# A two-layer transformer block on eight cores: a reordered prologue, attention weights and values in float32, and the last three expert ranks' input products in float32

## The chip, the cores and the metric

One Trainium2 chip, all 8 of its cores. Each core runs the same program on its own two of the 16 batch entries (NT = 2, 128 tokens of 256 numbers each); no core waits for another. The metric is device time in microseconds of the slowest core. A profiled execution also has a span, from its first to its last instruction.

Engines are named as the profile names them: PE (TensorE, matrix products; PEld is its weight load), DVE (VectorE), ACT (ScalarE), POOL (GpSimd), SP (SyncE, which only issues transfers here). Each reads its own queue of instructions in order and meets the others at semaphores.

## The reference

```python
x = x + tanh(g_xattn[0]) * L0_xattn(layernorm(x), ctx, ...)   # prologue: a gated product with W_in, context added by a decaying scan
x = x + tanh(g_ffn[0])   * L0_ffn(layernorm(x), ...)          # routed feed-forward, 8 experts, top 2
x = x + tanh(g_xattn[1]) * L1_xattn(layernorm(x), ctx, ...)   # cross attention, 16 heads of 64, with a null key
x = x + tanh(g_ffn[1])   * L1_ffn(layernorm(x), ...)          # latent attention, 16 heads of 8, then a gated feed-forward

def L0_ffn(x, Wg, bg, W0, b0, W1, b1, W2, b2):
    top_vals, top_idx = top_k(x @ Wg + bg, 2)
    w = softmax(top_vals)
    combine = sum(one_hot(top_idx, 8) * w[..., None], axis=-2)
    h = einsum('td,edh->eth', x, W0) + b0        # 256 -> 1024
    g = silu(einsum('td,edh->eth', x, W1) + b1)
    y = einsum('eth,ehd->etd', h * g, W2) + b2   # 1024 -> 256
    return einsum('te,etd->td', combine, y)

def L1_xattn(x, context, Wq, Wkv, null_kv, Wout, ln_scale, ln_bias):
    q = heads(x @ Wq) * 64 ** -0.5
    k, v = split(context @ Wkv)                  # 512 -> 2 x 1024, the null key and value put ahead
    out = softmax(q k^T) v
    return layernorm(out @ Wout) * ln_scale + ln_bias
```

L1_ffn projects to 16 latent heads (8 numbers each for query, key and value), does softmax attention, projects out, and applies a top-2 gated feed-forward of 8 experts to that.

## The kernel before

**Products in two halves.** PE runs bfloat16. A float32 number is split into a high part (the upper 16 bits of weights, read in place, or a rounded copy of activations) and a low part (what is left, rounded to bfloat16). A product is then three passes, high by high, high by low and low by high (`PASSES`). Making the low parts of weights is `W.low`, at L217: on DVE one instruction of 128x2048, on POOL four pieces of 128x512. `on_vector` says who makes which. Weight chunks of 128x2048 float32 lie in a ring of 8 slots (`Stream`): four for keys and values, 24 for the routed experts (three a rank), then Wq, Wout and eight for the dense feed-forward. PE's products take the raw weights (`g_ws_raw`) and their lows (`g_ws_lows`) from there.

**The order** of each engine's work is written out by hand in one block an engine at the end of the kernel; the order of calls there is the order in the queue.

**Prologue.** PE turns tokens, context and weights (float32 products with an identity), fans out small rows, and runs the float32 products with W_in (`dp.products`, L395 and L397). DVE then makes the residual (L492), the statistics (L611) and the normalised tokens z (L617), which PE turns (L630) for the router's logits (L840). DVE takes from them the top two experts of each token, L846 to L852, PE counts them (L859 to L864), and DVE computes ranks and row indices (L873 to L882). POOL issues indirect gathers of expert weights with these indices (L195). Each token group of rank r (the experts sorted by load, capacities 256, 256, 170, 128, 102, 86, 74, 64) is gathered with a product of a placement matrix (L1014), copied by ACT and DVE in halves (L1021, L1026). Beside that PE makes the keys (L546) and values (L558) of the context; each is copied as a high half by ACT (L566, L575) and a low half by DVE (L570, L580).

**Routed feed-forward.** 22 groups of hidden tiles: four for each of ranks 0 to 2, two for each of ranks 3 to 7. `up` (L1094) makes the two input products of a group, `down` (L1116) the output product of the one before. Weight columns are read with a stride of 8, `m:HID0:self.TILES`. DVE makes the lows of the two input chunks of every rank, between groups, POOL those of the output chunk.

**Cross attention.** Scores (L1486, L1489) are turned, ACT takes their exponential twice, once as a bfloat16 high half and once as float32 in place, and DVE subtracts for the low half (L1618). PE then sums each head's row with columns of ones (L1501) and multiplies by the values (L1508), in three passes. One of four banks has its high half copied by DVE (`ON_VECTOR`). Outputs are turned (L1519) and projected with Wout (L1530).

**Latent attention.** After a norm (L617, L630) come projections (L1814, L1823), scores (L1839), the maxima of DVE (L1936, L1940), turned scores (L1854, L1856), exponentials (L1910, L1911), low halves (L1948), values (L1867), the output product (L1887). Its constants and weights are split by POOL beside the routed part (L1766, L1768).

**Keep-clock.** `S.keep_clock(pe, bank, n)` issues n matmuls of 512 columns whose result nobody reads (L144), so that PE has work where it would wait.

## Time and profile before

| | before |
|---|---|
| median of 3 runs | 310.05 us (308.8 to 326.94) |
| profiled execution, its own time | 308.04 us |
| its span (slowest core, core 1) | 306.0 us |
| spans of the eight cores | 298.2 to 306.0 us |
| stages of core 1: prologue / routed / cross / latent / dense | 0-59 / 59-181 / 181-222 / 222-255 / 255-306 us |

All times are in microseconds from the first instruction of the core unless marked ns. L217 is line 217 of the kernel. In a row of the timeline a run of like instructions is one row, `x8` of them, its time from the first start to the last end; the brackets hold the idle time ahead of it on its engine and what ended it. Matmuls overlap, so the time of one is best read from the start of one row to that of the next. A float32 call of PE is two instructions in these counts. The clock of PE has two levels, and a stretch's clock is given as a share of the higher.

### The profile page before, as it was taken

The numbers are of one execution on the slowest core, as the hardware profiler recorded it, in microseconds if no ns is written. First come the engines' busy times: TensorE is split into PE (matmuls) and PEld (weight loads), VectorE is DVE, ScalarE is ACT, GpSimd is POOL, SyncE is SP. The second block draws the span as 40 slices with busy tenths as digits, with TensorE's granted clock in tenths as the row PEclk, the third lists the DMA queues.
The fourth block names the chain that finished last, engine by engine and source line by source line (L and its number), as shares of the span: only waits on it lengthen the run. The fifth ranks groups of instructions, "written<-read, shape, count | busy, mean of one in ns | idle before, by whom it ended". The sixth has DMA issues, their size and how long they took to land.

```text
span 306.0 us, 6510 instructions; the slowest of 8 cores (298.2 to 306.0 us)
## 1 busy us (share of the span) xinstructions
PE 264.0 (86%) x2717; PEld 211.3 (69%) x2717; DVE 195.7 (64%) x384; ACT 116.9 (38%) x268; POOL 156.7 (51%) x171
## 2 busy tenths in 40 slices
PE   3898689597995999999989969889969479999992
PEld 2676544386894886789989937676737357888882
DVE  4598780869589266567998444886665872744442
ACT  2715030234252152344443344193133465653550
POOL 3364397199389363437997960133999940000000
PEclk9958959889798799999999999999989756999999
DMA  6993196096183066369868799900040000000001
GB/s 165 315 270 80 40 306 206 4 346 201 39 255 120 0 235 182 148 222 317 268 232 313 238 277 272 311 28 1 2 137 2 0 2 2 0 2 0 2 0 35
DMA packets 15122, 42.64 MB, mean 139 GB/s; under 512 B 1838, under 2 KB 8934, under 8 KB 11510
## 3 DMA queue, kind: packets, MB, share of 16 engines
q0 software_dynamic: 3456, 25.17, 25.2%
q1 hardware_dynamic: 11340, 16.93, 18.6%
q8 instruction: 21, 0.34, 0.5%
q10 hardware_dynamic: 298, 0.14, 0.2%
q14 instruction: 7, 0.06, 0.1%
HBM read 41.97 MB, written 0.26 MB: 138 GB/s over the span
## 4 chain that ended last, share of the span: by engine, by line
PE 69%; DVE 19%; issue 5%; ACT 5%; POOL 1%; DVEq 0%; POOLq 0%
PE banks L1094 17%; PE banks L1116 11%; PE banks L1246 7%; PE banks L1260 7%; PE banks L558 3%; PE banks L546 2%; DVE g_ws_lows L217 2%; PE banks L1814 2%; PE banks L1149 2%; PE banks L1530 2%; PE banks L1437 2%; PE banks L144 2%; DVE g_la_mx L1936 2%; DVE g_n_z L617 1%; DVE g_xa_pt L1618 1%
## 5 line engine op out<-in xcount | busy, mean ns | idle before, releaser
L217 POOL TENSOR_TENSOR g_ws_lows<-g_ws_raw 128x512 bf16<-128x512 f32 x80 | 87.1, 1123 | 11.2 <-DMA g_ws_raw<-in_L_xattn_Wkv 8.9
L195 POOL DMA_INDIRECT g_ws_raw<-in_L_ffn_W,g_ws_idx x24 | 33.1, 1378 | 48.9 <-PE banks L1094 27.5
L1094 PE MATMUL banks<-e_ztr,g_ws_raw 128*128 128x256 bf16 (+6 forms) x512 | 48.9, 248 | 3.3 <-DVE g_kv_v L580 3.3
L217 DVE TENSOR_TENSOR g_ws_lows<-g_ws_raw 128x2048 bf16<-128x2048 f32 x18 | 51.3, 2853 | 0.0
L1094 PEld LDWEIGHTS banks<-e_ztr,g_ws_raw 128*128 128x128 bf16 x512 | 43.4, 157 | 5.6 <-issue 3.7
L1185 DVE SCALAR_TENSOR_TENSOR banks<-banks,g_eb_col,g_e_acted 128x256 f32<-128x256 f32 (+6 forms) x64 | 19.6, 365 | 29.1 <-PE banks L1094 29.1
L1160 ACT ACTIVATE g_e_acted<-banks,g_eb_col 128x256 f32<-128x256 f32 (+6 forms) x64 | 19.7, 380 | 47.4 <-PE banks L1094 47.4
L1116 PE MATMUL banks<-g_ws_raw,g_e_hg 128*128 128x256 bf16 (+5 forms) x176 | 27.5, 284 | 3.7 <-DVE g_e_hg L1191 2.4
L1094 PE MATMUL banks<-e_ztr,g_ws_lows 128*128 128x256 bf16 (+6 forms) x256 | 27.3, 244 | 0.0
L1284 DVE TENSOR_TENSOR g_e_hg<-banks,g_e_hg 128x512 bf16<-128x512 f32 x16 | 11.1, 691 | 21.6 <-ACT g_e_hg L1279 21.6
L1116 PEld LDWEIGHTS banks<-g_ws_raw,g_e_hg 128*128 128x128 bf16 (+5 forms) x176 | 17.7, 106 | 10.0 <-DVE g_e_hg L1191 2.7
L1094 PEld LDWEIGHTS banks<-e_ztr,g_ws_lows 128*128 128x128 bf16 x256 | 22.7, 155 | 0.5
L1260 PE MATMUL banks<-g_ws_raw,g_e_hg 128*128 128x256 bf16 x128 | 22.3, 275 | 0.0
L1246 PE MATMUL banks<-g_sh_zt,g_ws_raw 128*128 128x256 bf16 x128 | 19.8, 279 | 0.0
L1275 ACT ACTIVATE banks<-banks,g_eb_col 128x256 f32<-128x256 f32 x32 | 13.0, 444 | 17.0 <-PE banks L1246 17.0
L1165 ACT ACTIVATE g_e_hg<-banks 128x512 bf16<-128x512 f32 (+5 forms) x22 | 11.3, 514 | 20.8 <-DVE banks L1185 20.6
L1260 PE MATMUL banks<-g_ws_lows,g_e_hg 128*128 128x256 bf16 x64 | 17.3, 270 | 0.0
L144 PE MATMUL banks<-g_sh_ones 128*128 128x512 bf16 x56 | 16.0, 419 | 0.0
L1116 PE MATMUL banks<-g_ws_lows,g_e_hg 128*128 128x256 bf16 (+4 forms) x88 | 15.0, 281 | 0.0
L1191 DVE TENSOR_TENSOR g_e_hg<-banks,g_e_hg 128x512 bf16<-128x512 f32 (+5 forms) x22 | 12.8, 580 | 3.1 <-ACT g_e_hg L1165 3.1
L138 ACT ACT_TABLE_LOAD x10 | 12.8, 1283 | 3.4 <-issue 3.2
L1246 PEld LDWEIGHTS banks<-g_sh_zt,g_ws_raw 128*128 128x128 bf16 x128 | 12.6, 100 | 2.1 <-DVE g_e_hg L1284 0.3
(334 smaller groups left out, 482.6 us busy)
## 6 DMA issues: line engine op xcount, KB each, us to landing
g_ws_raw<-in_L_ffn_w SPq DMA_DIRECT2D x16, 512.0 KB, 9.1
g_ws_raw<-in_L_xattn_Wkv SPq DMA_DIRECT2D x4, 1024.0 KB, 13.2
g_ws_raw<-in_L_xattn_Wq SPq DMA_DIRECT2D x1, 1024.0 KB, 7.5
g_ws_raw<-in_L_xattn_Wout SPq DMA_DIRECT2D x1, 1024.0 KB, 9.8
dp_ctx<-in_ctx SPq DMA_DIRECT2D x1, 512.0 KB, 5.4
g_ws_raw<-in_L_ffn_W,g_ws_idx POOLq DMA_INDIRECT x24, 8.7
g_sh_x<-in_x SPq DMA_DIRECT2D x1, 256.0 KB, 2.8
dp_win<-in_L_xattn_W_in SPq DMA_DIRECT2D x1, 256.0 KB, 6.2
```

The lines of the kernel that those rows point to most:

```text
L138: act.activation(self.table[:, self.tables:self.tables + 1], self.ones[:, 0:1], func)
L144: pe.matmul(self.ps[:, bank, :], self.ones[:, 0:P], self.ones[:, :], start=True, stop=True)
L195: pool.indirect_dma_start(out=self.raw[:, i % self.SLOTS, :], out_offset=None, in_=self.tables[which], in_offset=bass.IndirectOffsetOnAxis ...
L217: eng.tensor_tensor(self.lows[:, i % self.SLOTS, cols], self.raw[:, i % self.SLOTS, cols], self.tops(i)[:, cols], ALU.subtract).then_inc(s ...
L1094: mm = pe.matmul(self.S.ps[:, bank, i * cap:(i + 1) * cap], self.stream.part(chunk, wp, KD)[:, k, m:HID0:self.TILES], self.ztr[:, r % 2, a ...
L1116: mm = pe.matmul(self.S.ps[0:rows, self.YB[r % 2], st * D:(st + 1) * D], self.hg[:, n % self.SLOTS, ap, at:at + rows], self.stream.part(ch ...
L1160: act.activation(self.acted[:, n % 2, cols], self.S.ps[:, self.GB[n % 2], cols], ACT.Silu, bias=bias).then_inc(self.s_act, 1)
L1185: dve.scalar_tensor_tensor(out=bank[:, cols], in0=bank[:, cols], scalar=bias, in1=self.acted[:, n % 2, cols], op0=ALU.add, op1=ALU.mult).t ...
L1191: dve.tensor_tensor(self.hg[:, n % self.SLOTS, 1, cols], self.S.ps[:, self.UB[n % 2], cols], self.hg[:, n % self.SLOTS, 0, cols], ALU.subt ...
L1246: mm = pe.matmul(self.product_bank(n)[:, i * T:(i + 1) * T], self.in_weights(e, wp)[:, k, m * P:m * P + P], self.S.zt[:, ap, k, :], start= ...
L1260: mm = pe.matmul(self.S.ps[:, self.YB[e % 2], b * D:(b + 1) * D], self.hg[:, n % self.SLOTS, ap, i * T + b * P:i * T + (b + 1) * P], self. ...
L1275: act.activation(src, src, ACT.Gelu, bias=self.bcol[:, 0, col:col + 1]).then_inc(self.s_prod, 1)
```

## The change

- **Prologue order.** PE: `fan` comes ahead of the turns, the keep-clock block of 4 ahead of the products goes and the block of 2 stands there, and the wait for the scaled weights comes after the first product. DVE makes the picks ahead of the scaled weights. ACT does the gates ahead of the copies. The lows of key chunks 2 and 3 go from DVE to POOL, which first waits until z is made. The bias rows are split by ACT and DVE, no longer by POOL. Keys, values and biases are interleaved in another order on PE, and the router's weights come earlier on DVE.
- **Values of the context** are copied once by ACT, as float32, with a column of ones beside each head's 64; DVE makes no low half.
- **Cross and latent attention.** The exponentials are written once, as float32; their low halves are gone; the row sum is the 65th column of the value product (9th in latent attention, as before), a float32 product in place of three bfloat16 passes. Outputs are normalised by halves. Keep-clock matmuls stand in other places.
- **Ranks 5, 6 and 7** (`WHOLE_RANK = 5`) have their tokens and input weights multiplied as float32, with no lows. Their tokens are placed from both halves into one float32 sum.
- **Lows of gathered input weights** are laid out tile by tile, so PE reads them contiguously.
- **POOL's order.** One dense low ahead of the null values, the second after the divisions, then a wait for the latent norm's z before the others. Twelve keep-clock matmuls in place of six ahead of `n2.turn`.

The diff, cut to what is spoken of:

```diff
@@ -170,12 +172,16 @@
         self.s_gathered = [c.sem(f"gathered{i}") for i in range(self.SLOTS)]
         self.s_lowp, self.s_lowv, self.s_used = (c.sem(n) for n in ("lowp", "lowv", "used"))
+    def whole(self, i):
+        return self.FFN0 + 3 * WHOLE_RANK <= i < self.Q and (i - self.FFN0) % 3 != 2
     def on_vector(self, i):
         if i < self.FFN0:
...
+    def by_tile(self, t):
+        return t.rearrange("p (k j m) -> p k m j", k=KD, m=HID0 // P)
+    def low_tile(self, i, k, m):
+        return self.lows[:, i % self.SLOTS, k * HID0 + m * P:k * HID0 + (m + 1) * P]
     def low(self, eng, i):
         self.landed(eng, i)
+        if self.gathers(i) and (i - self.FFN0) % 3 != 2:
+            eng.tensor_tensor(self.lows[:, i % self.SLOTS, :].rearrange("p (k m j) -> p k m j", k=KD, m=HID0 // P),
+                              self.by_tile(self.raw[:, i % self.SLOTS, :]), self.by_tile(self.tops(i)), ALU.subtract).then_inc(self.s_lowv, 1)
+            return
         pieces = 1 if self.on_vector(i) else self.PIECES
         for n in range(pieces):
...
@@ -393,6 +413,8 @@
         for b in range(NT):
             out = self.S.ps[:, self.PRODB, b * D:(b + 1) * D]
             pe.matmul(out, self.pick[:, b, :], self.cg[:, b, :], start=True, stop=False)
+            if b == 0:
+                self.by_dve.wait(pe, "wTs")
             for k in range(KD):
                 mm = pe.matmul(out, self.zT[:, b, k * P:k * P + P], self.winT[:, k, :], start=False, stop=(k == KD - 1))
         mm.then_inc(self.by_pe.sem, 1)
...
-        for a in range(2):
-            for k in range(KD):
+        joined = r >= WHOLE_RANK
+        for k in range(KD):
+            for a in range(2):
                 for b in range(NT):
                     mm = pe.matmul(self.part_of_dispatch(r, a, k), self.zs[:, b, a, k:D:KD], self.place[:, b, self.slots(r)],
-                                   start=(b == 0), stop=(b == NT - 1))
+                                   start=(b == 0 and not (joined and a)), stop=(b == NT - 1 and not (joined and a == 0)))
         mm.then_inc(self.s_disp, 1)
+    def tokens_of(self, r):
+        tokens = self.ztr[:, r % 2, :]
+        return tokens.bitcast(F32) if r >= WHOLE_RANK else tokens
...
@@ -1067,6 +1094,11 @@
             copy = act.activation(self.pt[0:rows, r % 2, st, :], self.S.ps[0:rows, self.DB, st * T:(st + 1) * T], ACT.Copy)
         copy.then_inc(self.s_pt, 1)
+    def in_weights(self, r, chunk, wp, k, m):
+        if r >= WHOLE_RANK:
+            return self.stream.words(chunk)[:, k, m:HID0:self.TILES]
+        return self.stream.low_tile(chunk, k, m) if wp == 1 else self.stream.part(chunk, 0, KD)[:, k, m:HID0:self.TILES]
     def up(self, pe, n):
         r, ms = self.groups[n]
...
@@ -1091,9 +1124,9 @@
                 for i, m in enumerate(ms):
                     for k in range(KD):
                         at = (2 * ap + k) * cap
-                        mm = pe.matmul(self.S.ps[:, bank, i * cap:(i + 1) * cap], self.stream.part(chunk, wp, KD)[:, k, m:HID0:self.TILES],
-                                       self.ztr[:, r % 2, at:at + cap], start=(i == 0 and j == 0 and k == 0),
-                                       stop=(j == 2 and k == KD - 1), skip_group_check=True)
+                        mm = pe.matmul(self.S.ps[:, bank, i * cap:(i + 1) * cap], self.in_weights(r, chunk, wp, k, m),
+                                       self.tokens_of(r)[:, at:at + cap], start=(i == 0 and j == 0 and k == 0),
+                                       stop=(j == len(passes) - 1 and k == KD - 1), skip_group_check=True)
                         if (n, which, j, i, k) == (0, 0, 0, 0, 0):
...
-        pe.wait_ge(self.s_tl, 4 * b + 2 * half + 2)
-        if half == 1:
-            for m in range(MI):
-                for p in range(2):
-                    for ap in range(2):
-                        at = p * MI + m
-                        mm = pe.matmul(self.S.ps[:, 4 * b + 2, at:at + 1], self.pt[:, b, ap, 2 * (m // 4) + p, (m % 4) * P:(m % 4 + 1) * P],
-                                       self.S.ones[:, 0:1], start=(ap == 0), stop=(ap == 1))
-            mm.then_inc(self.s_pv, 1)
-        for m in range(4 * half, 4 * half + 4):
-            for p in range(2):
+        pe.wait_ge(self.s_ex, 4 * b + 2 * half + 2)
+        for p in range(2):
+            for m in range(4 * half, 4 * half + 4):
                 h = 2 * m + p
-                for n, (wp, ap) in enumerate(PASSES):
-                    mm = pe.matmul(self.S.ps[:, 4 * b + half, (h % 8) * XDH:(h % 8 + 1) * XDH],
-                                   self.pt[:, b, ap, 2 * half + p, (m % 4) * P:(m % 4 + 1) * P],
-                                   self.kv.v[:, wp, b, h * XDH:(h + 1) * XDH], start=(n == 0), stop=(n == 2))
+                mm = pe.matmul(self.S.ps[:, 4 * b + h // 4, (h % 4) * (XDH + 1):(h % 4 + 1) * (XDH + 1)],
+                               self.pt[:, b, 2 * half + p, (m % 4) * P:(m % 4 + 1) * P], self.kv.v[:, b, h, :], start=True, stop=True)
         mm.then_inc(self.s_pv, 1)
     def turn_outputs(self, pe, b):
...
@@ -1858,14 +1878,12 @@
     def values(self, pe, b, half):
-        pe.wait_ge(self.s_vlo, 1)
         for i in (2 * half, 2 * half + 1):
-            pe.wait_ge(self.s_tl, 4 * b + i + 1)
+            pe.wait_ge(self.s_ex, 4 * b + i + 1)
             for g in range(LG):
                 h = 4 * g + i
-                for n, (wp, ap) in enumerate(PASSES):
-                    mm = pe.matmul(self.S.ps[:, 4 * b, h * self.VW:(h + 1) * self.VW], self.cross.pt[:, b, ap, i, g * P:(g + 1) * P],
-                                   self.v[:, wp, b, h, :], start=(n == 0), stop=(n == 2))
+                mm = pe.matmul(self.S.ps[:, 4 * b, h * self.VW:(h + 1) * self.VW], self.cross.pt[:, b, i, g * P:(g + 1) * P],
+                               self.v[:, b, h, :], start=True, stop=True)
         if half == 1:
...
@@ -2035,7 +2038,9 @@
             gate1.consts(pool)
             W.low(pool, 0)
             W.low(pool, 1)
-            biases.split(pool, W.lows[:, 7, :])
+            n0.normalised(pool)
+            W.low(pool, 2)
+            W.low(pool, 3)
             pool.wait_ge(router.s_idx, 1)
             low = lambda n: W.low(pool, Stream.FFN0 + n)
             for n in range(4):
@@ -2071,12 +2076,15 @@
             low(23)
             W.low(pool, Stream.Q)
             W.low(pool, Stream.OUT)
+            W.low(pool, Stream.FFN1)
             for b in range(NT):
                 cross.null_values(pool, b)
             for b in range(NT):
                 for half in range(2 if b < NT - 1 else 1):
                     cross.divide_on_pool(pool, b, half)
-            for i in range(Stream.FFN1, Stream.N):
+            W.low(pool, Stream.FFN1 + 1)
+            n2.split(pool)
+            for i in range(Stream.FFN1 + 2, Stream.N):
                 W.low(pool, i)
         @block.scalar
...
@@ -2172,33 +2183,36 @@
             dp.count_hits(pe)
             dp.fan_scales(pe)
             dp.sum_steps(pe)
+            dp.fan(pe, router)
+            dp.turn_tokens(pe)
+            dp.turn_weights(pe)
+            kv.turn(pe)
             S.keep_clock(pe, 7, 2)
-            dp.turn_tokens(pe)
-            kv.turn(pe)
-            dp.turn_weights(pe)
-            dp.fan(pe, router)
-            S.keep_clock(pe, 7, 4)
             dp.products(pe)
             kv.keys(pe, 0, low=False)
             kv.keys(pe, 1, low=False)
             n0.turn(pe)
             kv.keys(pe, 0, low=True)
             router.logits(pe, turned_whole, n0.s_hi)
+            kv.keys(pe, 1, low=True)
             kv.keys(pe, 2, low=False)
-            kv.keys(pe, 1, low=True)
             router.count(pe)
             kv.keys(pe, 3, low=False)
             kv.keys(pe, 2, low=True)
+            kv.values(pe, 0, low=False)
             kv.keys(pe, 3, low=True)
+            kv.values(pe, 0, low=True)
             biases.turn(pe, GB7, router)
-            for q in range(3):
-                kv.values(pe, q)
+            kv.values(pe, 1, low=False)
+            kv.values(pe, 1, low=True)
             pe.wait_ge(biases.s_cols, 2)
             ffn0.dispatch(pe, 0)
-            kv.values(pe, 3)
+            for q in (2, 3):
+                kv.values(pe, q, low=False)
+                kv.values(pe, q, low=True)
             for n in range(N0 + LAG + 1):
                 if n < 2:
-                    pe.wait_ge(kv.s_vlo, 3 + n)
+                    pe.wait_ge(kv.s_v, 3 + n)
                 if LAG <= n < N0 + LAG:
                     ffn0.down(pe, n - LAG)
                 if n < N0:
@@ -2230,35 +2244,34 @@
                 cross.scores(pe, 1, half)
             cross.turn_maxima(pe, 0)
             S.keep_clock(pe, 0, 2)
-            cross.turned_scores(pe, 0, 0)
+            for half in range(2):
+                cross.turned_scores(pe, 0, half)
+            cross.values(pe, 0, 0)
             cross.turn_maxima(pe, 1)
-            cross.turned_scores(pe, 0, 1)
-            cross.turned_scores(pe, 1, 0)
-            cross.values(pe, 0, 0)
-            cross.turned_scores(pe, 1, 1)
             cross.values(pe, 0, 1)
-            cross.values(pe, 1, 0)
...
-            S.keep_clock(pe, 3, 7)
-            cross.values(pe, 1, 1)
+            for half in range(2):
+                cross.turned_scores(pe, 1, half)
             cross.turn_outputs(pe, 0)
-            S.keep_clock(pe, 7, 3)
+            for half in range(2):
+                cross.values(pe, 1, half)
             cross.project(pe, 0)
             cross.turn_outputs(pe, 1)
-            S.keep_clock(pe, 1, 4)
+            S.keep_clock(pe, 6, 4)
             cross.project(pe, 1)
             la.biases(pe)
-            S.keep_clock(pe, 7, 6)
+            S.keep_clock(pe, 7, 12)
             n2.turn(pe)
             S.keep_clock(pe, 7, 4)
             la.project(pe)
             S.keep_clock(pe, 5, 4)
-            for b in range(NT):
-                la.scores(pe, b)
+            la.scores(pe, 0)
+            S.keep_clock(pe, 5, 9)
+            la.scores(pe, 1)
             la.turn_maxima(pe, 0)
-            la.turned_scores(pe, 0, 0)
...
             dp.context(dve)
+            dp.picks(dve)
             dp.scale_weights(dve)
-            dp.picks(dve)
             dp.bias(dve)
             for b in range(NT):
                 kv.context_low(dve, b)
             router.consts_dve(dve, dp)
             dp.residual(dve)
             n0.normalise(dve)
-            W.low(dve, 2)
             router.shifted(dve, dp.gres[:, KD:KD + E])
             for turn in range(2):
                 router.choose(dve, turn)
@@ -2311,22 +2323,18 @@
             router.places(dve)
             ffn0.mark(dve, 0)
             ffn0.tokens_low(dve)
-            W.low(dve, 3)
+            biases.low(dve)
             router.order_biases(dve)
             for q in range(4):
                 kv.keys_low(dve, q)
+            router.weights(dve)
             W.low(dve, Stream.FFN0)
-            kv.values_low(dve, 0)
-            kv.values_low(dve, 1)
             ffn0.dispatched_low(dve, 0)
             W.low(dve, Stream.FFN0 + 1)
-            kv.values_low(dve, 2)
-            kv.values_low(dve, 3)
-            router.weights(dve)
             for r in range(1, E):
                 ffn0.mark(dve, r)
-            steps = {1: 3, 2: 4, 4: 6, 5: 7, 6: 9, 7: 10, 11: 12, 12: 13, 14: 15, 15: 16, 16: 18, 17: 19, 18: 21, 19: 22}
+            steps = {1: 3, 2: 4, 4: 6, 5: 7, 6: 9, 7: 10, 11: 12, 12: 13}
             for n in range(N0 + LAG):
                 if 1 <= n <= N0:
                     ffn0.low(dve, n - 1)
...
```

## Rows read from the trace of the kernel before

**Rows 1.** the page: busy time of each engine, and the chain that ended last

```profile
PE 264.0 (86%) x2717; PEld 211.3 (69%) x2717; DVE 195.7 (64%) x384; ACT 116.9 (38%) x268; POOL 156.7 (51%) x171
...
PE 69%; DVE 19%; issue 5%; ACT 5%; POOL 1%; DVEq 0%; POOLq 0%
```

**Rows 2.** busy time (instructions) by stretch, then clock, DMA share, GB/s

```profile
core 1: us, PE busy (x) PEld busy (x) DVE busy (x) ACT busy (x) POOL busy (x), PEclk, DMA share, GB/s
0.00:59.00 59.00, 45.16 (x242) 30.14 (x243) 38.48 (x88) 17.89 (x37) 29.41 (x54) 0.86 0.62 179
59.00:181.00 122.00, 112.50 (x1183) 98.00 (x1184) 84.62 (x147) 43.37 (x116) 86.92 (x80) 0.94 0.63 206
181.00:222.00 41.00, 36.74 (x603) 27.99 (x602) 29.00 (x58) 17.30 (x35) 14.27 (x12) 1.00 0.44 136
222.00:255.00 33.00, 24.09 (x291) 16.50 (x290) 21.40 (x35) 14.44 (x29) 26.14 (x26) 0.73 0.10 33
...
240.40:257.20 16.80, 13.41 (x190) 9.52 (x187) 9.71 (x19) 9.68 (x21) 7.74 (x8) 0.50 0.00 1
```

**Rows 3.** timeline of PE: start, time, line, operation xcount, [idle before <-releaser]

```profile
2.90 1.01 PE L344 MATMUL banks<-dp_tri,g_ws_lows 1*128 1x1 f32 x4 [2.90 <-POOL g_sh_ident L303]
...
16.63 1.91 PE L397 MATMUL banks<-dp_winT,dp_zT 128*128 128x256 f32 x4
...
27.74 1.03 PE L840 MATMUL banks<-g_g_wraw,g_sh_zt 128*128 128x8 f32 x8
...
204.32 0.95 PE L1501 MATMUL banks<-g_sh_ones,g_xa_pt 128*128 128x1 bf16 x32 [0.53 <-DVE g_xa_pt L1618]
...
205.13 1.56 PE L1508 MATMUL banks<-g_kv_v,g_xa_pt 128*128 128x64 bf16 x48
...
206.53 1.67 PE L144 MATMUL banks<-g_sh_ones 128*128 128x512 bf16 x7
...
244.47 0.80 PE L1867 MATMUL banks<-g_la_v,g_xa_pt 128*128 128x9 bf16 x24
```

**Rows 4.** timeline of PE, the first expert product

```profile
58.93 1.55 PE L1094 MATMUL banks<-e_ztr,g_ws_raw 128*128 128x256 bf16 x8 [3.28 <-DVE g_kv_v L580]
```

**Rows 5.** timeline of DVE

```profile
19.51 1.14 DVE L822 TENSOR_SCALAR rt_slots<-dp_iota_i 128x256 bf16<-128x256 int32 x1
...
23.60 2.80 DVE L617 TENSOR_SCALAR g_n_z<-g_sh_x,g_n_mv,g_n_rstd 128x256 f32<-128x256 f32 x2
...
26.33 2.28 DVE L217 TENSOR_TENSOR g_ws_lows<-g_ws_raw 128x2048 bf16<-128x2048 f32 x1
...
31.34 0.17 DVE L852 TENSOR_TENSOR g_g_mask<-g_g_best,g_g_second 128x16 bf16<-128x16 f32 x1
...
69.34 5.08 DVE L217 TENSOR_TENSOR g_ws_lows<-g_ws_raw 128x2048 bf16<-128x2048 f32 x1
...
221.43 1.26 DVE L1662 SCALAR_TENSOR_TENSOR g_sh_x<-g_n_z,g_xa_rstd,g_sh_x 128x256 f32<-128x256 f32 x1
...
224.33 1.46 DVE L617 TENSOR_SCALAR g_n_z<-g_sh_x,g_n_mv,g_n_rstd 128x256 f32<-128x256 f32 x2
```

**Rows 6.** timeline of POOL in the prologue

```profile
12.25 8.25 POOL L217 TENSOR_TENSOR g_ws_lows<-g_ws_raw 128x512 bf16<-128x512 f32 x8 [8.86 <-DMA g_ws_raw<-in_L_xattn_Wkv]
```

**Rows 7.** timeline of PE, one group of rank 5 and the next wait

```profile
146.78 1.14 PE L1094 MATMUL banks<-e_ztr,g_ws_raw 128*128 128x86 bf16 x16
...
149.72 0.44 PE L1014 MATMUL banks<-e_place,e_zs 128*128 128x74 bf16 x8
...
156.28 1.07 PE L1116 MATMUL banks<-g_ws_raw,g_e_hg 128*86 128x256 bf16 x8 [1.27 <-issue]
```

**Rows 8.** timelines of PE and ACT, two attention stages

```profile
212.04 0.39 PE L1530 MATMUL banks<-g_ws_raw,g_xa_ot 128*128 128x256 bf16 x2 [0.42 <-DVE g_xa_ot L1640]
...
227.69 6.54 PE L1814 MATMUL banks<-g_sh_zt,g_la_wqk 128*128 128x256 bf16 x48 [0.17 <-DVE g_sh_zt L644]
...
243.72 0.60 ACT L1910 ACTIVATE g_xa_pt<-banks 128x512 bf16<-128x512 f32 x1 [0.68 <-PE banks L1854]
```

More of the change, by code:

```diff
@@ L218, in low, with words @@
                               ).then_inc(self.s_lowv if self.on_vector(i) else self.s_lowp, 1)
+    def words(self, i):
+        return self.raw[:, i % self.SLOTS, :].rearrange("p (k c) -> p k c", k=KD)
     def ready(self, eng, i):
         mine = self.on_vector(i)
-        eng.wait_ge(self.s_lowv if mine else self.s_lowp, (1 if mine else self.PIECES) * sum(self.on_vector(j) == mine for j in range(i + 1)))
+        eng.wait_ge(self.s_lowv if mine else self.s_lowp, (1 if mine else self.PIECES) * sum(self.on_vector(j) == mine and not self.whole(j) for j in range(i + 1)))
     def part(self, i, a, k, at=0, size=WIDTH):
```

208 lines of the change are left out of this document (93 added, 115 removed).

## The prediction, made before the changed kernel was run

> **What bounds the kernel now.** I read the page's list of engines first and its chain of work second: TensorE (PE) is busy 86% of the span and carries 69% of the chain that ended last; VectorE (DVE) has 19% of it, ScalarE (ACT) 5% [rows 1]. So what counts is PE's work and its holes. The table by stage comes next [rows 2]. The prologue (0 to 59 us) has 13.8 us without matmuls and a clock of 0.86; the routed feed-forward (59 to 181) 9.5 us and 0.94; cross attention (181 to 222) 4.3 us and 1.00; latent attention (222 to 255) 8.9 us and 0.73. Inside the last, 240.4 to 257.2 stands at 0.50, the lower of the clock's two levels (1.2 GHz of 2.4), although PE is busy for 13.4 of these 16.8 us [rows 2]. Last come the timelines of PE, DVE and GpSimd (POOL), for what each hole waits on. The profiled execution takes 308.04 us, a span of 306.0 and 2.0 around it; the median of the runs is 310.05. The sum is made on 308.04, and 2.0 is added to compare with the median.
>
> **Prices of a matmul [rows 3].** A bfloat16 one of 64 columns costs 29 ns (48 from 205.13 to 206.53), one of one column 25 ns (32 from 204.32 to 205.13), one of 9 columns no more than 33 even at the lower clock (24 in 0.80). A float32 one is two instructions of the trace. Eight of them with 8 columns take 1.03 us, so about 0.112 us each at the full clock; four with one column at the lower clock take 1.01, about 0.213 each; with 256 columns four take 1.91 at the lower clock, 0.427 each, so half of that at the full one. A keep-clock matmul is 0.24 (seven in 1.67).
>
> **1. Prologue (before 65 us).** Now PE's float32 products start at 16.6, at the lower clock; the normalised tokens z are two DVE instructions that take 2.80 from 23.60; logits are at 27.7; the router's mask is made by small DVE operations of 0.17, the last at 31.34; and the first expert products start at 58.93 after a hole of 3.28 behind DVE's low half of the values [rows 3 to 5]. The change drops a block of four keep-clock matmuls, moves fan and picks ahead, and drops one wait of the products until after their first matmul: they start near 13.4, run warm, and end near 16.0. The three casts that DVE makes next beside POOL's pieces (the last 1.14 [rows 5]) then set the residual, at 17.9. POOL now waits for z before it goes on; queued behind that wait are the lows of key chunks 2 and 3 and the gathers. So z is made beside an idle POOL, in about 0.9 in place of 2.80, and is ready near 21.1, 5.3 earlier; logits end at 23.3.
>
> Against it, POOL then makes these two lows, eight pieces of 1.03 (8.25 for eight [rows 6]), from 21.2 to 29.8, beside the router's small operations, which now run beside an idle POOL. The pair at 23.60 shows what that costs: 2.80 beside pieces, where the pair at 224.33 takes 1.46; and a DVE low that began at 69.34 beside pieces took 5.08, against the 2.28 that such a low takes beside none [rows 5]. I price each router step with two operands in SBUF at one piece boundary while pieces run, about 1 us: mask at 30.8 (now 31.5), indices for the gathers at 32.8, two steps of PE and seven of DVE later. PE has nothing from about 25.9 to 31 and falls to the lower clock for a stretch (2.2 us). From the router's count PE has 15.8 us of work to the first expert products: keys 3, two lows, values, biases, dispatch. DVE's low of values is gone; what is late next is DVE, whose router weights and first two weight lows run beside POOL's splits. That gives the first products at 50.6, the second group at 56.3 where 65.0 is now. Taken: -8.5. Bounds: -5 (every step blocked and the clock low twice) and -12 (none blocked). The bias split leaves POOL for ACT and DVE, at 1 us each in places where both wait: nothing; without that cover +1.
>
> The Trainium skill, "SBUF — State Buffer", section "SBUF: two separate sides", says that VectorE and GpSimd share a pair of ports under an exclusive lock, and that the loser is blocked for the other's whole instruction. The row of 2.80 agrees with it.
>
> **2. Lows laid by tile.** 48 matmuls of 86 columns whose weight columns are strided take 2.94, 61 ns each [rows 7]; contiguous ones space at 29 [rows 3]. Only the low products of ranks 3 and 4 gain (16 a group for the two tensors, four groups, some 10 ns of it left beside the columns): -0.6. Ranks 0 to 2 are bound by their columns. DVE reads with a stride of 32 bytes: nothing to twice 2.28 for each of ten, 23 in all, of which a group's 5 us of products hides more than half; taken 0, bound +10.
>
> **3. Ranks 5 to 7 whole.** A group's input products are 48 bfloat16 matmuls, 146.78 to 149.72, 2.94 us [rows 7]. After: 32 instructions of 0.112 to 0.116, 3.65. Six groups: +4.3. Six DVE lows go, and with them the 1.27 that PE stood before 156.28 [rows 7]; a cover of 0.4 more is used up in dispatch. Net +3.4; lower bound +2.5. Upper bound: a strided float32 load may cost what stride costs bfloat16, 61 for 29; 0.112 becomes 0.24, 32 x 0.12 more in six groups, +23, less 2 of holes: +21 over the present. I take the contiguous row: a float32 instruction is already nearly twice the 61 of a strided bfloat16 load, so stride has room in it.
>
> The Trainium skill (same page, section "Door 1: The DMA port swizzle") says that each access that crosses to a new 16-byte line pays a penalty. Here every element has a line of its own; by that rule alone the upper end would hold (rival D).
>
> **4. Cross attention.** A head costs three value matmuls of 29 and two row sums of 25, 137 ns; after it two of 112, 224. For 32 heads +2.8. ACT makes 8 exponentials for 15 and DVE no low halves; PE's waits of 0.53 and 0.42 for DVE go [rows 3, 8]; six more keep-clock matmuls come, 1.4. Net +3.3; bounds +1.5 (keep-clock in holes) and, if the clock falls in the stage, 5.5 more.
>
> **5. POOL's later waits, and 12 keep-clock matmuls for 6.** The residual takes 1.26 and z 1.46 beside POOL's pieces [rows 5]; now POOL waits for both, behind it only lows of the dense feed-forward, needed after 255: -1.5. The projections take 6.54 for 48 [rows 8], a part of it at the lower clock; a keep-clock matmul has 512 columns and takes 0.21 to 0.24, so 256 columns take 0.11 or more, 48 of them 5.4: -1.1. Net -2.6; bounds 0 and -3.5.
>
> **6. Latent attention.** Values are 96 bfloat16 matmuls, hidden behind ACT's exponentials at 0.5 spacing, from 243.72 on [rows 8]. After: 64 instructions, 7.2 us at the full clock and 13.7 at the lower one. DVE's maxima still leave PE idle after the scores; nine keep-clock matmuls between the scores shorten the first hole, not the second. And the row at 0.50 shows that narrow matmuls do not lift the clock though PE is 80% busy [rows 2]. So I take the lower clock: values from 243.5 on, 13.7 of them, 1.9 of output biases and the first batch's projection between, and a tail of 2.7 give 261.8 for the end that now is 253.4: +8.4. Bound below: at the full clock the values go beside the exponentials, +0.2, and the dense feed-forward starts warm, -0.8: 9.0 less.
>
> **Sum.** -8.5 - 0.6 + 3.4 + 3.3 - 2.6 + 8.4 = +3.4; 308.04 + 3.4 = 311.4; with 2.0 for the median 313.4. Forecast: 313.
>
> **Rivals.**
> B, faster: the clock holds through latent attention, 313 - 9 = 304, and with the prologue at -11, 301.5. For it: nine keep-clock matmuls in the hole, and float32 that occupies PE without a break, as the products do from 16.63. Against: the 0.50 of [rows 2]. Chance 0.26.
> C, slower: one mechanism, the clock falls in cross attention, since narrow float32 takes the place of the dense bfloat16 that now goes at 1.00 [rows 2]: 313 + 5.5 = 318.5. It decides once values and first projection run at 0.5. Against: six more keep-clock matmuls. Chance 0.18.
> D, slower: strided float32 loads at double, 331. Chance 0.05.
> E, slower: strided reads double ten DVE lows and they come late for the first ranks, 323. Chance 0.06.
> F, slower: the router is blocked at all 12 steps and once more behind each gather, prologue gain nil, 321.5. Against: the small steps are short and get in at each piece's end. Chance 0.09.
> That a part leaves PE's work as it is can't be: its instruction counts change with it.
>
> **How the numbers follow.** The forecast (A) has 0.36, with a range of its own of 308 to 317. 2% of 310.05 is 6.2, about what a measurement of this kernel can tell from no change: faster is below 303.85, slower above 316.25. Faster: 0.24 of B, 0.02 of A, 0.26. Slower: 0.05 of A, 0.14 of C, all of D and E, 0.06 of F, 0.36. Same: the rest, 0.38. The range of 301 to 321 leaves out D, E, half of F and a little of B.
>
> **What would show it.** First expert products near 50.6; router operations of about 1 us beside POOL's lows 2 and 3; input products of rank 5 at 3.65 a group; cross values at 224 ns a head; a clock of 0.5 from the turned latent scores to the gate; POOL idle while z is made. I am wrong if the latent stretch stands at full clock (B), a strided float32 instruction is over 0.2 us (D), DVE's lows by tile are well over 2.28 with POOL idle (E), or the first expert products start after 56 (F).

## The result, and the profile after

| | before | changed |
|---|---|---|
| median of the runs | 309.43 us (308.49 to 326.94, 4 runs) | 357.23 us (353.41 to 374.58, 4 runs) |
| span of the profiled execution | 306.0 us (core 1) | 355.4 us (core 0) |

The changed kernel takes 1.149 times as long, 95% interval 1.133 to 1.166. Forecast were 313 us in a range of 301 to 321, so it was far too low. In some executions, of the kernel before too, the cores of one die (four of the eight) are granted a lower clock throughout and the time is longer; where a kernel below had such executions, its time is that of the others.

The page of the changed kernel: engines, the chain, and three groups (line, engine, operation, count, then busy us and mean ns of one).

```profile
PE 312.6 (88%) x2510; PEld 259.7 (73%) x2510; DVE 185.7 (52%) x358; ACT 110.7 (31%) x255; POOL 172.1 (48%) x177
...
PEclk9987998899969999968685559995999965799999
...
L1127 PE MATMUL banks<-e_ztr,g_ws_raw 128*128 128x256 bf16 (+6 forms) x512 | 81.3, 321 | 1.2 <-DVE e_ztr L1053 1.2
...
L1127 PEld LDWEIGHTS banks<-e_ztr,g_ws_raw 128*128 128x128 bf16 (+1 forms) x512 | 76.1, 219 | 3.5 <-issue 1.6
...
L228 DVE TENSOR_TENSOR g_ws_lows<-g_ws_raw 128x2048 bf16<-128x2048 f32 x10 | 49.4, 4943 | 0.0
```

PE is busy 312.6 us, not 264.0 [rows 1], with fewer instructions (2510 for 2717). PE's idle time in the whole span is nearly as before (42.8 us for 42.0), so over the span single instructions became dearer. A DVE low takes 4.94 us in the mean, where one beside an idle GpSimd took 2.28 [rows 5]. The stages of core 0 (columns as in [rows 2]):

```profile
core 0: us, PE busy (x) PEld busy (x) DVE busy (x) ACT busy (x) POOL busy (x), PEclk, DMA share, GB/s
0.00:50.80 50.80, 40.97 (x238) 29.22 (x239) 38.65 (x93) 19.16 (x38) 33.09 (x58) 0.93 0.68 207
50.80:150.20 99.40, 80.82 (x768) 66.39 (x769) 75.53 (x94) 29.36 (x75) 76.25 (x60) 0.93 0.46 157
150.20:217.90 67.70, 66.54 (x321) 62.89 (x320) 10.92 (x36) 13.49 (x42) 26.96 (x27) 0.67 0.50 161
217.90:264.50 46.60, 42.03 (x493) 33.95 (x493) 22.20 (x48) 13.65 (x28) 11.43 (x9) 0.89 0.31 92
264.50:303.60 39.10, 35.17 (x290) 28.17 (x289) 15.49 (x29) 10.58 (x23) 24.41 (x24) 0.78 0.08 28
303.60:355.40 51.80, 47.03 (x407) 39.04 (x405) 22.94 (x60) 24.50 (x52) 0.00 (x0) 0.96 0.02 6
```

The prologue ends 8.1 us earlier (50.8 for 58.9, clock 0.93 for 0.86). Ranks 0 to 4 (50.8 to 150.2) take 99.4, where core 1 took 87.9 before (58.9 to 146.8). There the loss is waiting: PE is busy for 80.8 us, and was for 81.6. Ranks 5 to 7 (150.2 to 217.9) take 67.7 where 34.2 stood, at a clock of 0.67. Cross attention to its last projection takes 46.6 for 38.8 (to 219.7 before), latent attention to its output product 39.1 for 33.7 (to 253.4). That is 8.1 down, 11.5, 33.5, 7.8 and 5.4 up, and 0.8 down in the dense part: 49.3 of the 49.4 in the span. The timeline of PE:

```profile
50.78 1.07 PE L1127 MATMUL banks<-e_ztr,g_ws_raw 128*128 128x256 bf16 x8 [1.18 <-DVE e_ztr L1053]
...
150.24 7.81 PE L1127 MATMUL banks<-e_ztr,g_ws_raw 128*128 128x86 f32 x32
...
168.87 1.85 PE L1149 MATMUL banks<-g_ws_raw,g_e_hg 128*86 128x256 bf16 x8
...
237.60 2.62 PE L1538 MATMUL banks<-g_kv_v,g_xa_pt 128*128 128x65 f32 x16
...
241.88 3.67 PE L1538 MATMUL banks<-g_kv_v,g_xa_pt 128*128 128x65 f32 x16 [1.45 <-ACT g_xa_pt L1583]
...
251.63 3.69 PE L1538 MATMUL banks<-g_kv_v,g_xa_pt 128*128 128x65 f32 x32
```

The first expert products start at 50.78. A group of rank 5 takes 7.6 us (150.24 to 157.85), 0.237 for each of 32 instructions, where 48 bfloat16 ones took 2.94 [rows 7]. The last three rows are cross attention's values: 16 in 2.62, 16 in 3.67 (0.22 each, lower clock), 32 in 3.69 (0.112, full clock).

A strided group takes about the same at either clock, as two of them show (columns as in [rows 2]): the one from 161.06 took 7.60 at a clock of 0.90, the one from 192.00 took 7.48 at 0.50.

```profile
161.00:168.70 7.70, 7.70 (x36) 7.70 (x34) 0.00 (x0) 1.00 (x4) 0.96 (x1) 0.90 0.42 143
192.00:199.50 7.50, 7.50 (x34) 7.50 (x34) 0.00 (x0) 0.93 (x4) 5.01 (x6) 0.50 0.00 0
```

The timeline of DVE:

```profile
27.45 0.17 DVE L868 TENSOR_REDUCE g_g_top<-g_g_lg 128x2 f32<-128x16 f32 x1
27.65 0.87 DVE L869 TENSOR_TENSOR g_g_pr<-g_g_lg,g_g_top 128x16 f32<-128x16 f32 x1
28.44 2.06 DVE L765 SCALAR_TENSOR_TENSOR g_g_best<-g_g_lg,g_g_top,g_g_desc 128x8 f32<-128x8 f32 x2
...
90.31 8.28 DVE L228 TENSOR_TENSOR g_ws_lows<-g_ws_raw 128x2048 bf16<-128x2048 f32 x1
...
109.61 3.98 DVE L228 TENSOR_TENSOR g_ws_lows<-g_ws_raw 128x2048 bf16<-128x2048 f32 x1
```

Beside GpSimd's pieces the router's operations with two operands in SBUF waited (0.87, and 2.06 for two), while a reduction with one operand took 0.17. The lows by tile take 3.95 to 3.98 alone, for 2.28 [rows 5], and 4.2 to 8.3 beside GpSimd, for 2.5 to 5.2 on core 1 before.

### The profile page after: what moved, and what is told of

The parts are those of the page before. It is cut to its first block and busy times, and to the rows that moved or that the text cites. A ratio compares the mean times of both kernels' runs of the same rounds, so it can differ in the third digit from the quotient of the medians.

```text
span 355.4 us, 6065 instructions; the slowest of 8 cores (345.3 to 355.4 us)
## 1 busy us (share of the span) xinstructions
PE 312.6 (88%) x2510; PEld 259.7 (73%) x2510; DVE 185.7 (52%) x358; ACT 110.7 (31%) x255; POOL 172.1 (48%) x177
## 5 line engine op out<-in xcount | busy, mean ns | idle before, releaser
L234 POOL TENSOR_TENSOR g_ws_lows<-g_ws_raw 128x512 bf16<-128x512 f32 x88 | 94.6, 1111 | 50.2 <-DMA g_ws_raw<-in_L_ffn_w 14.3
L1127 PE MATMUL banks<-e_ztr,g_ws_raw 128*128 128x256 bf16 (+6 forms) x512 | 81.3, 321 | 1.2 <-DVE e_ztr L1053 1.2
L1127 PEld LDWEIGHTS banks<-e_ztr,g_ws_raw 128*128 128x128 bf16 (+1 forms) x512 | 76.1, 219 | 3.5 <-issue 1.6
L228 DVE TENSOR_TENSOR g_ws_lows<-g_ws_raw 128x2048 bf16<-128x2048 f32 x10 | 49.4, 4943 | 0.0
L1149 PE MATMUL banks<-g_ws_raw,g_e_hg 128*128 128x256 bf16 (+5 forms) x176 | 31.9, 318 | 5.6 <-DVE g_e_hg L1224 5.6
L1149 PEld LDWEIGHTS banks<-g_ws_raw,g_e_hg 128*128 128x128 bf16 (+5 forms) x176 | 21.0, 124 | 13.4 <-DVE g_e_hg L1224 6.2
L1127 PE MATMUL banks<-e_ztr,g_ws_lows 128*128 128x256 bf16 (+3 forms) x160 | 18.8, 249 | 1.3 <-DVE g_ws_lows L228 1.3
L146 PE MATMUL banks<-g_sh_ones 128*128 128x512 bf16 x73 | 19.2, 397 | 0.0
L1451 POOL TENSOR_TENSOR g_xa_o<-g_xa_pn,g_xa_nv 128x1024 f32<-128x1024 f32 x2 | 3.9, 1931 | 23.6 <-ACT g_xa_pn L1578 23.6
L1149 PEld LDWEIGHTS banks<-g_ws_lows,g_e_hg 128*128 128x128 bf16 (+4 forms) x88 | 9.9, 115 | 7.0 <-POOL g_ws_lows L234 4.0
L1127 PEld LDWEIGHTS banks<-e_ztr,g_ws_lows 128*128 128x128 bf16 x160 | 12.9, 101 | 2.5 <-DVE g_ws_lows L228 1.5
```

The source lines that it names most:

```text
L146: pe.matmul(self.ps[:, bank, :], self.ones[:, 0:P], self.ones[:, :], start=True, stop=True)
L228: eng.tensor_tensor(self.lows[:, i % self.SLOTS, :].rearrange("p (k m j) -> p k m j", k=KD, m=HID0 // P), self.by_tile(self.raw[:, i % sel ...
L234: eng.tensor_tensor(self.lows[:, i % self.SLOTS, cols], self.raw[:, i % self.SLOTS, cols], self.tops(i)[:, cols], ALU.subtract).then_inc(s ...
L1127: mm = pe.matmul(self.S.ps[:, bank, i * cap:(i + 1) * cap], self.in_weights(r, chunk, wp, k, m), self.tokens_of(r)[:, at:at + cap], start= ...
L1149: mm = pe.matmul(self.S.ps[0:rows, self.YB[r % 2], st * D:(st + 1) * D], self.hg[:, n % self.SLOTS, ap, at:at + rows], self.stream.part(ch ...
```

## The experiments

**One and two: is it the stride of the float32 weights?**

```diff
# contig_f32
-            return self.stream.words(chunk)[:, k, m:HID0:self.TILES]
+            return self.stream.words(chunk)[:, k, m * P:(m + 1) * P]
# bf16_ranks
-WHOLE_RANK = 5
+WHOLE_RANK = 8
-            steps = {1: 3, 2: 4, 4: 6, 5: 7, 6: 9, 7: 10, 11: 12, 12: 13}
+            steps = {1: 3, 2: 4, 4: 6, 5: 7, 6: 9, 7: 10, 11: 12, 12: 13, 14: 15, 15: 16, 16: 18, 17: 19, 18: 21, 19: 22}
```

> The changed kernel with one edit: the float32 input products of ranks 5 to 7 read 128 neighbouring weight columns (m*128 to m*128+127) instead of every eighth. The hidden units then don't match the biases and output weights, so that part of the result isn't the reference's; the work is the same. Theory S (the stride of the float32 weight load is the price): a group of 32 instructions falls from 7.6 us to 3.6 or 3.7, six groups give 23 to 24, and 3 to 5 more as the clock stays up in the output products between: 357 - 27 = 330. Rival N (float32 of 64 to 86 columns is that dear in itself, or the low clock is the cause): a group stays at 7.6 and the time at 357.

> The changed kernel with ranks 5 to 7 back in bfloat16 halves (WHOLE_RANK 8 and the six DVE lows in their places), lows still laid by tile. Theory: 2.9 us a group in place of 7.6, six groups 28, 4 more from the clock: 325. DVE has six more lows of 3.95, of which a group's 5 us hides most, so at most 3 us given back. Rival: these lows become the bound of the late groups (3.95 and the other DVE work over 5 us) and only 20 comes back: 337.

Measured: contig_f32 323.72 (322.58 and 324.86), 33.5 less than the changed kernel and 6.3 below the 330 that the theory of the stride gave. bf16_ranks 330.11 (one execution), 27 less. The timeline of contig_f32, and its stretch of ranks 5 to 7 (columns as in [rows 2]):

```profile
147.98 3.70 PE L1127 MATMUL banks<-e_ztr,g_ws_raw 128*128 128x86 f32 x32
...
152.23 1.07 PE L1149 MATMUL banks<-g_ws_raw,g_e_hg 128*102 128x256 bf16 x8
```

```profile
150.50:184.20 33.70, 31.77 (x297) 30.52 (x298) 9.95 (x34) 12.18 (x38) 22.12 (x23) 1.00 0.81 269
```

A group of 32 instructions now takes 3.70, 0.112 each, and nothing changed but the addresses. The clock there is 1.00, not 0.67, with the same float32 work. So the strided groups had also brought the clock down, and the output products beside them paid (168.87 in the changed kernel: 1.85 for eight; 152.23 here: 1.07). Six groups x 3.9 = 23.4 is the stride itself; most of the other 10 is that clock (an estimate: PE is busy for all but 1.2 and 1.9 us of the two stretches, so it isn't waiting). Contiguous float32 costs nothing against bfloat16: ranks 5 to 7 take 33.7 here and 34.2 in the kernel before. The Trainium skill, "SBUF — State Buffer", section "Door 1: The DMA port swizzle", with its penalty for each access to a new 16-byte line, agrees with 0.237 for 0.112. bf16_ranks lies between its theory (325) and its rival (337): its DVE has six more lows by tile, and in its ranks 5 to 7 PE waits 2.2 us for them and up to 3.4 at once ahead of an output product.

**Three, four and twelve: the lows laid by tile.**

```diff
# lows_flat: contiguous on DVE, strided on PE, as before
-        if self.gathers(i) and (i - self.FFN0) % 3 != 2:
-            eng.tensor_tensor(self.lows[:, i % self.SLOTS, :].rearrange("p (k m j) -> p k m j", ...), ...)
-            return
-        return self.stream.low_tile(chunk, k, m) if wp == 1 else self.stream.part(chunk, 0, KD)[:, k, m:HID0:self.TILES]
+        return self.stream.part(chunk, wp, KD)[:, k, m:HID0:self.TILES]
# ffn_before: this and WHOLE_RANK = 8
# lows_scatter: by tile, but in the order of the input
-            ...rearrange("p (k m j) -> p k m j"), self.by_tile(raw), self.by_tile(tops)
+            ...rearrange("p (k m j) -> p k j m"), split(raw), split(tops)   # split: "p (k j m) -> p k j m"
```

> The changed kernel with the lows of the gathered input weights laid as before: DVE reads and writes in order, PE reads the lows with stride. Theory L (the strided DVE read, 3.95 alone and 7.7 to 8.3 beside GpSimd, where 2.28 and 5.1 stood before, makes the waits of ranks 0 to 2): a low is back at 2.28 alone, the waits of 1.8 to 6.2 us in the first ranks go, 357 - 11 = 346. Rival (the waits come from GpSimd's own queue or the gathers, which start in a new place): within 2 us of 357.

> The changed kernel with both: ranks 5 to 7 in bfloat16 halves and all lows laid as before. What stays changed is the prologue, the two attentions and the later waits of GpSimd. Theory by adding stages: first expert products 8 earlier, cross attention 5 later, latent 5.5 longer: 310 + 2.5 = 312.5. Rival (the prologue's gain is lost in the first ranks, since gathers start no earlier and the ring of slots is full): 318 to 320.

> The changed kernel with DVE's lows by tile made in the order of the input: it reads the weights in order and writes the bfloat16 low with a stride of 256 bytes, the same layout for PE. Theory R (the strided read of two float32 inputs costs the 1.7 us more a low): 2.28 a low alone, and the kernel at 343 as with lows laid as before. Rival W (any side with a stride costs it): 3.9 or more a low, 357 or above.

Measured: lows_flat 343.04, 14.2 less; ffn_before 308.16, ratio to the kernel before 1.001 (0.998 to 1.005); lows_scatter 406.84, 50 more. The groups of DVE's lows in lows_flat, then lows_scatter (count, busy us, mean ns):

```profile
L230 DVE TENSOR_TENSOR g_ws_lows<-g_ws_raw 128x2048 bf16<-128x2048 f32 x10 | 31.5, 3146 | 0.0
```

```profile
L229 DVE TENSOR_TENSOR g_ws_lows<-g_ws_raw 128x2048 bf16<-128x2048 f32 x10 | 98.5, 9852 | 0.0
```

The timeline shows single ones at 2.28 in lows_flat, 3.95 with the strided read, 9.3 with the strided write. So the strided read does cost the 1.7 us of theory R (lows_flat against the changed kernel), but theory R's forecast of 343 for lows_scatter fell and rival W held: a stride on the writing side costs 7 us, four times as much. Where the loss goes: DVE makes the low between the two halves of a group's work. PE's longest waits from the first expert product to 150 (line waited for, us in total, times, longest), in the changed kernel (core 0), then in lows_flat (core 2):

```profile
PE banks L1177 <- issue: 6.2, 1, 6.2
PE banks L1149 <- DVE g_e_hg L1224: 5.6, 3, 1.9
PE banks L1149 <- POOL g_ws_lows L234: 3.7, 1, 3.7
```

```profile
PE banks L1145 <- DVE g_e_hg L1220: 3.5, 2, 3.3
PE banks L1173 <- issue: 3.3, 1, 3.3
```

The wait of 6.2 ends at 100.07, behind DVE's low of 8.28. GpSimd is held up as well. In the changed kernel (timeline of GpSimd) four of its pieces take 9.37 beside two DVE lows, where four take 4.02 from 63.72, and PE's wait of 3.7 is for a GpSimd low, 0.7 in lows_flat:

```profile
69.87 9.37 POOL L234 TENSOR_TENSOR g_ws_lows<-g_ws_raw 128x512 bf16<-128x512 f32 x4 [2.12 <-DMA g_ws_raw<-in_L_ffn_W,g_ws_idx]
```

The two parts of the routed change together are 357.2 - 308.2 = 49. The addresses alone are 33.5 and the lows alone 14.2, 47.7 of it. By way of bf16_ranks it is 27 and then 22, since its late ranks have lows by tile too. What is left after them is the sum of prologue and attentions, and that is nothing, 4.3 below the 312.5 that adding the stages gave.

**Five: latent attention back in bfloat16 halves** (from ffn_before).

```diff
# ffn_latent_before
-            act.activation(self.cross.pt[:, b, i, :], bank, ACT.Exp, scale=self.SCALE).then_inc(self.s_ex, 1)
+            act.activation(self.half(b, 0, i), bank, ACT.Exp, scale=self.SCALE)
+            act.activation(bank, bank, ACT.Exp, scale=self.SCALE).then_inc(self.s_ex, 1)
...
+                for n, (wp, ap) in enumerate(PASSES):
+                    mm = pe.matmul(out, self.half(b, ap, i)[:, g * P:(g + 1) * P], self.v[:, wp, b, h, :], start=(n == 0), stop=(n == 2))
```

> The changed kernel with the routed part as before and the latent attention's values and weights back in bfloat16 halves (all eight exponentials twice on ACT, DVE's low halves, three passes), the order of its calls as changed. What stays is the prologue, float32 cross attention, GpSimd's later waits. Theory: latent values end 6 to 7 us earlier than in the kernel with the routed part as before: 308.2 - 6.5 = 301.7. Rival (ACT's doubled exponentials set the pace again and take the place of the float32 products): 305.

Measured: 299.45, ratio to the kernel before 0.968 (0.963 to 0.974), 8.7 below ffn_before, where 6.5 was expected. It is faster than both kernels. In ffn_before, two stretches of core 1, one of core 0, then the timeline of PE on core 1, and its first row of values on core 0:

```profile
231.50:236.00 4.50, 2.26 (x66) 1.66 (x66) 2.97 (x4) 2.44 (x6) 4.50 (x5) 1.00 0.00 0
236.00:251.10 15.10, 15.10 (x76) 14.46 (x71) 0.55 (x3) 2.42 (x6) 9.44 (x10) 0.50 0.00 1
```

```profile
232.60:236.00 3.40, 1.77 (x33) 1.37 (x33) 1.17 (x2) 2.19 (x6) 3.40 (x5) 0.50 0.02 5
```

```profile
236.07 7.00 PE L1881 MATMUL banks<-g_la_v,g_xa_pt 128*128 128x9 f32 x32
...
243.96 3.58 PE L1881 MATMUL banks<-g_la_v,g_xa_pt 128*128 128x9 f32 x16
```

```profile
236.08 7.00 PE L1881 MATMUL banks<-g_la_v,g_xa_pt 128*128 128x9 f32 x32
```

And in ffn_latent_before (core 1), two stretches and the timeline:

```profile
232.30:235.80 3.50, 1.85 (x34) 1.37 (x34) 2.85 (x5) 3.45 (x9) 3.50 (x5) 0.50 0.02 5
235.80:241.60 5.80, 4.90 (x104) 3.70 (x102) 4.09 (x8) 4.74 (x11) 5.80 (x7) 0.50 0.00 0
```

```profile
235.80 1.12 PE L1884 MATMUL banks<-g_la_v,g_xa_pt 128*128 128x9 bf16 x36
...
241.13 0.49 PE L1884 MATMUL banks<-g_la_v,g_xa_pt 128*128 128x9 bf16 x12 [0.43 <-DVE g_xa_pt L1955]
```

On core 1 of ffn_before the clock stands at 1.00 up to 236.0 and at 0.50 through the values, while PE is busy for all 15.10 of them. It looks as if the float32 products of nine columns let it fall, but on most cores they can't have. On core 0 the clock fell at 232.5, and the first value product starts at 236.08; on six of the eight cores it fell 0.1 to 3.6 us ahead of that product, on the other two 0.1 and 0.4 after it. And in ffn_latent_before, with values in bfloat16, it had fallen at 232.2, 3.6 ahead of them, and stood at 0.50 to their end all the same. What lies ahead of the fall is the stretch in which PE waits for DVE's maxima: it was busy for 2.26 of the 4.50 us before 236.0 on core 1 and for 2.81 of the 4.10 before 232.5 on core 0, although nine keep-clock matmuls stand there. That these waits bring the clock down is argued from this, not tested. What is shown is that the float32 values need not bring it down; on most cores they find it low, they don't lift it, and each costs double there. They take 15.1 us with what lies between; in halves the values end at 241.6, 5.8 after they began, at the same lower clock.

**Six: would keep-clock matmuls between them hold the clock?**

```diff
# latent_keep, from ffn_before, in Latent.values
+                if i > 0 and g < 3:
+                    self.S.keep_clock(pe, 4 * b + i, 1)
```

> The changed kernel with the routed part as before, and 18 keep-clock matmuls (512 columns) between the float32 value products of latent attention. Theory C (the lower clock doubles these 64 instructions, and they don't lift it because they are narrow): the clock is back at 1.0 within the values, which cost 0.11 each for the most part; 18 x 0.21 = 3.9 is paid, 5 to 6 gained, and the dense part starts warm: 306 to 308. Rival (a float32 weight load takes 0.21 whatever the clock, or the clock stays low): 308.2 + 5 to 7 = 314.

Measured: 312.44 and 313.10, 4 to 5 more than ffn_before. In latent_keep (core 5), the stretch and four rows of PE:

```profile
236.80:256.00 19.20, 19.20 (x94) 16.96 (x89) 0.55 (x2) 2.42 (x6) 9.44 (x10) 0.51 0.00 1
```

```profile
239.22 0.43 PE L1881 MATMUL banks<-g_la_v,g_xa_pt 128*128 128x9 f32 x2
...
239.50 0.59 PE L146 MATMUL banks<-g_sh_ones 128*128 128x512 bf16 x1
...
239.88 0.44 PE L1881 MATMUL banks<-g_la_v,g_xa_pt 128*128 128x9 f32 x2
```

18 matmuls of 512 columns in 19.2 us left it at 0.51: a round of two float32 instructions and one keep-clock matmul takes 0.66 (239.22 to 239.88), where at the full clock it would be 2 x 0.112 and 0.21, 0.43. The clock did not come back, so theory C's forecast of 306 to 308 fell and the rival's second half (the clock stays low, 314) held. Its first half fell: that a float32 instruction costs 0.11 at full clock and 0.22 at the lower is shown by cross attention's rows above. These matmuls came after the fall (on core 0 at 231.2, with the first value product at 234.63), so the run shows that they don't lift the clock there, not what matmuls in the hole ahead would do. That was not tested.

**Seven to eleven: the prologue alone.** From the kernel before: the new orders, GpSimd's wait for z and the bias split, with values still in halves (prologue); the same with GpSimd's later waits and 12 keep-clock matmuls for 6 (prologue_waits); and the first again, without those, with the lows of key chunks 2 and 3 left on DVE (prologue_lows_dve).

```diff
# prologue
             W.low(pool, 1)
-            biases.split(pool, W.lows[:, 7, :])
+            n0.normalised(pool)
+            W.low(pool, 2)
+            W.low(pool, 3)
# prologue_lows_dve
             n0.normalise(dve)
+            W.low(dve, 2)
...
+            W.low(dve, 3)
             biases.low(dve)
```

> The kernel before with the new prologue alone (orders of the engines, lows of key chunks 2 and 3 on GpSimd behind z, bias split on ACT and DVE), values still in bfloat16 halves with DVE's low half, everything after it as before. Theory: the first expert products at 51 to 53 in place of 59, all of it kept to the end: 308.2 - 7 = 301. Rival (the gain is given back in the first expert ranks, as gathers and lows come no earlier): 306 to 308.

> The kernel before with the new prologue alone, measured once more, since most of its executions had one die at a lower clock. Theory: its two undisturbed executions (298.25 and 299.08) are its time, 9 to 10 under the kernel before: 0.965 to 0.97 of it. Rival (what the first expert ranks give back): 0.985 or more.

> The same, and also GpSimd's later waits (one dense low ahead of the null values, the rest behind the latent norm's z) and 12 keep-clock matmuls for 6 ahead of its turn. Theory: the residual and z of the latent norm run beside an idle GpSimd, 1.5 less, and the projections at the full clock, 1.1 less: 298.5. Rival (the clock falls before or after by another block, or dense lows come late): 301 as without it.

> New prologue, GpSimd's later waits and 12 keep-clock matmuls for 6, the rest as before, once more for the same reason. Theory: 2 to 2.6 below the new prologue alone, 296. Rival (the two edits are worth nothing, since the clock falls elsewhere): equal to it.

> The new prologue without one part: the lows of key chunks 2 and 3 stay on DVE (2.28 each, where they were), GpSimd waits for z and does neither. Theory (the move to GpSimd slows the router's small operations, which now wait for GpSimd's pieces: 1.5 us with PE idle ahead of the count): the mask comes earlier, the count at 29 in place of 31.5, but the key products of chunk 3 wait for DVE; the first expert products at 50 to 52, equal within 1 us. Rival (DVE is the bound of the prologue): first expert products 3 to 5 later, 302 to 304.

Measured: prologue 298.25, 299.08 and 299.77, so 8 to 10 below the kernel before. With GpSimd's later waits 304.69 and 300.06, where 298.5 and then 296 were expected, so no gain is shown, and what these waits are worth stays open. With lows on DVE 295.50, a single one. The timelines of DVE and PE in prologue, then in prologue_lows_dve (core 1):

```profile
25.34 2.06 DVE L748 SCALAR_TENSOR_TENSOR g_g_best<-g_g_lg,g_g_top,g_g_desc 128x8 f32<-128x8 f32 x2
...
28.45 0.96 DVE L745 SCALAR_TENSOR_TENSOR g_g_rest<-g_g_best,g_g_lg 128x16 f32<-128x16 f32 x1
```

```profile
31.21 0.20 PE L862 MATMUL banks<-g_g_mask,g_sh_ones 128*128 128x8 bf16 x2 [3.93 <-DVE g_g_mask L855]
```

```profile
25.91 0.36 DVE L748 SCALAR_TENSOR_TENSOR g_g_best<-g_g_lg,g_g_top,g_g_desc 128x8 f32<-128x8 f32 x2
...
27.12 0.36 DVE L748 SCALAR_TENSOR_TENSOR g_g_second<-g_g_rest,g_g_top,g_g_desc 128x8 f32<-128x8 f32 x2
```

```profile
28.16 0.20 PE L862 MATMUL banks<-g_g_mask,g_sh_ones 128*128 128x8 bf16 x2 [0.17 <-DVE g_g_mask L855]
...
34.65 1.05 PE L548 MATMUL banks<-kx_ctxT,g_ws_lows 128*128 128x256 bf16 x8 [1.77 <-DVE g_ws_lows L217]
```

The same pair of router operations takes 2.06 beside GpSimd's lows and 0.36 without them; PE waits 3.93 for the mask, or 0.17. The first expert products start at 50.95 and 48.54, so they are not equal within 1 us, as expected, nor later, as by the rival. Moving the lows of chunks 2 and 3 to GpSimd thus takes some 2 to 4 us of the gain back, although without the move PE waits 1.77 for a DVE low at 34.65. The gain itself comes from the rest, the order and z beside an idle GpSimd, and no run tells these two apart. The time of 295.5 rests on one execution.

## Why the prediction was wrong

**Step 1, prologue: held, in part by luck.** -8.5 for first products at 50.6 was taken; they start at 50.78, and the kernel with the prologue alone is 8 to 10 faster. z took 0.73 beside an idle GpSimd, for the 0.9 of the text. The router's operations with two operands in SBUF waited 0.8 to 1 us each beside the pieces, as priced. But z was ready at 23.4 where 21.1 was forecast, and the mask at 32.9 for 30.8; what came after was 2 us shorter than forecast, so two errors cancelled.

**Step 2, lows by tile: failed.** "Taken 0, bound +10" was measured as +14.2. The doubled price stood only in the bound; it came in at 3.95 for 2.28 alone and 4.2 to 8.3 beside GpSimd. What I had not worked out is what stands behind a low in DVE's queue: the product of hidden halves that PE needs next, and the outputs of the rank before. More than half of the extra was to be hidden; the ten lows took 49.4 us for 31.5 in lows_flat, 17.9 more, and 14.2 of that shows in the time.

**Step 3, ranks 5 to 7: failed, and with it the forecast.** Its upper bound was 0.24 an instruction, and 0.237 was measured. I took the lower bound on the ground that a float32 instruction already has room for stride in it. It has not: the contiguous one is at 0.112 and the strided one at 0.237. With contiguous weights the 3.65 of the sum would have been right (3.70). Here the sum was short even at its upper bound, +21, since it held the strides alone and not the clock, which at 0.67 slowed the output products: 33.5 in all. The rule of the Trainium skill that I quoted ("SBUF — State Buffer", section "Door 1: The DMA port swizzle") spoke for this end, and I gave it a chance of 0.05. The strided bfloat16 row, at 61 ns for 29, gave the factor of two, and no row spoke against it.

**Step 4, cross attention: term mis-sized.** +3.3 was taken. The stage took 38.2 to 38.8 on the eight cores before and 41.0 to 46.5 after: +2.2 on core 1, the only one where the clock stayed at 1.00, and +7.8 on core 0, the slowest, where 16 of the value products ran at the lower clock. So rival C's mechanism came true on seven of eight cores, for 3.4 to 10.2 us. What brought the clock down there was not tested.

**Steps 5 and 6, latent attention: held.** +8.4 and -2.6 were taken; 5.4 to 6.4 was measured in the stage (cores 0 and 1), and 8.7 for the values alone. I expected the clock to fall ahead of them in spite of the nine keep-clock matmuls, and on six of eight cores of ffn_before it did (experiment five). Step 5 by itself is not shown: the runs for it gave no gain.

Rivals D and E, given 0.05 and 0.06, both came true at once, and C on most cores. As single cases D and E gave 331 and 323, so 341 together; by the stages the lower clock about the strided groups adds about 10 and that in cross attention about 4.5 more on core 0. That is an estimate, and it comes near the 357.

## What to carry to other kernels

Before a float32 operand is read with a stride of 8 elements, price it at double on PE and at 1.7 times on DVE; or change the layout so that the stride falls on neither. A bound that a measured ratio supports, and that no row speaks against, is the value to take, not the end of a range. And look at what queues behind a longer instruction, and at when PE's clock fell, on several cores, before the work that ran at the lower clock is blamed for it.
